# Exact float32 matmuls of the mixing and of lora B written as three passes of rounded parts, with high parts first and other banks for the last blocks

**Trace summary.** One profiled execution on the slowest core, in us unless ns is written; L12 is line 12 of the kernel. 1 busy time (PEld: TensorE's weight loads), 2 busy tenths in 40 slices (PEclk: granted clock), 3 DMA queues, 4 the chain that ended last, 5 costly groups with the idle time before them and its releaser, 6 DMA issues.

```text
span 134.5 us, 2826 instructions
## 1 busy us (share of the span) xinstructions
PE 123.2 (92%) x964; PEld 118.1 (88%) x964; DVE 100.8 (75%) x233; ACT 73.0 (54%) x137; POOL 80.0 (59%) x95
## 2 busy tenths in 40 slices
PE   6858988999999999999999999999999999999830
PEld 6757977999999999999999999999999999989610
DVE  2366949987995998779488958895897868856673
ACT  1926496666447727565177716691469356425430
POOL 6879368782361857738647682769076942683070
PEclk9999999999999999999999999999999999999996
DMA  3618504400500300202004020000100020002004
GB/s 84 182 30 242 210 9 134 125 6 17 163 9 7 81 11 12 76 4 80 10 4 157 0 78 5 0 0 30 55 0 0 0 83 0 0 0 78 0 0 156
DMA packets 9265, 7.19 MB, mean 53 GB/s; under 512 B 3555, under 2 KB 8483, under 8 KB 9252
## 3 DMA queue, kind: packets, MB, share of 16 engines
q1 hardware_dynamic: 8688, 6.89, 17.0%
q10 hardware_dynamic: 436, 0.07, 0.3%
q0 software_dynamic: 128, 0.07, 0.3%
HBM read 4.93 MB, written 2.10 MB: 52 GB/s over the span
## 4 chain that ended last, share of the span: by engine, by line
PE 81%; DMA 6%; DVE 3%; POOL 3%; issue 2%; ACT 1%; SPq 1%; DVEq 0%
PE ps_g L279 6%; PE ps_g L281 6%; PE ps_g L280 6%; PE ps_z L279 6%; PE ps_o L279 6%; PE ps_z L280 5%; PE ps_z L281 5%; PE ps_o L280 5%; PE ps_o L281 5%; DMA wout<-in_wout 5%; PE ps_y L419 4%; PE ps_h L314 4%; POOL wcond L1213 3%; PE ps_y L279 3%; PE ps_y L280 2%
## 5 line engine op out<-in xcount | busy, mean ns | idle before, releaser
L1250 POOL TENSOR_TENSOR gsilu<-gclip,gsig 128x512 f32<-128x512 f32 x16 | 20.6, 1289 | 24.7 <-ACT gsig L1021 24.6
L1254 POOL TENSOR_TENSOR o_lo<-o,o_hi 128x512 fp32r<-128x512 f32 x15 | 19.3, 1287 | 10.8 <-ACT o_hi L1031 10.7
L279 PE MATMUL ps_g<-xnt_hi,win_hi 128*128 128x256 f32 x66 | 19.5, 296 | 0.0
L1031 ACT CAST o_hi<-o 128x512 fp32r<-128x512 f32 x15 | 9.3, 620 | 18.0 <-DVE o L668 18.0
L281 PE MATMUL ps_g<-xnt_hi,win_lo 128*128 128x256 f32 x66 | 18.6, 282 | 0.0
L280 PE MATMUL ps_g<-xnt_lo,win_hi 128*128 128x256 f32 x66 | 18.6, 281 | 0.0
L279 PE MATMUL ps_z<-xnt_hi,win_hi 128*128 128x256 f32 x62 | 18.6, 300 | 0.0
L279 PE MATMUL ps_o<-wout_hi,o_hi 128*128 128x256 f32 x60 | 17.7, 295 | 0.0
L280 PE MATMUL ps_z<-xnt_lo,win_hi 128*128 128x256 f32 x62 | 17.5, 283 | 0.0
L281 PE MATMUL ps_z<-xnt_hi,win_lo 128*128 128x256 f32 x62 | 17.5, 282 | 0.0
L280 PE MATMUL ps_o<-wout_lo,o_hi 128*128 128x256 f32 x60 | 16.9, 281 | 0.0
(11 more groups left out here) (166 smaller groups left out, 364.4 us busy)
## 6 DMA issues: line engine op xcount, KB each, us to landing
xrow<-in_x SPq DMA_DIRECT2D x8, 256.0 KB, 2.8
out<-xrow SPq DMA_DIRECT2D x7, 256.0 KB, 2.2
win<-in_win SPq DMA_DIRECT2D x4, 256.0 KB, 4.1
wdiag<-in_wcond SPq DMA_DIRECT2D x48, 4.0 KB, 1.6
wout<-in_wout SPq DMA_DIRECT2D x1, 512.0 KB, 6.2
wc<-in_wc SPq DMA_DIRECT2D x1, 256.0 KB, 2.8
out<-xrow SPq DMA_DIRECT2D x2, 128.0 KB, 1.8
la<-in_la SPq DMA_DIRECT2D x1, 128.0 KB, 2.6
```

Of the source, the lines that this page charges most:

```text
L279: mm(dst, stat[0], mov[0], start=start, stop=False, **kw)
L1031: nc.scalar.copy(o_hi[:, p], o[:, p]).then_inc(ohi_done[p], 1)
L1250: nc.gpsimd.tensor_tensor(gsilu[:, p], gclip[:, p], gsig[:, p], ALU.mult).then_inc(gsilu_done[p], 1)
L1254: nc.gpsimd.tensor_tensor(o_lo[:, p], o[:, p], o_hi[:, p].bitcast(F32), ALU.subtract).then_inc(olo_done[p], 1)
```

**Starting point.**

- time, median of 3 runs: 136.51 us (136.44 to 136.9)
- profiled execution: 136.33 us, span 134.5 us
- TensorE busy: 123.2 us (92%)
- VectorE busy: 100.8 us (75%)
- GpSimd busy: 80.0 us (59%)
- ScalarE busy: 73.0 us (54%)
- share of TensorE in the chain that ended last: 81%

**Reference program.**

```python
# x (64, 32, 256); conditions, adapter_idx: one integer per batch entry
h  = einsum('bct,bcd->bdt', x, w_cond[conditions])        # mixing, 32 x 32 per batch entry
xn = layernorm(h) * gamma + beta
z, gate = split(einsum('bsd,ed->bse', xn, W_in))          # 2 x 512 columns
o  = z * sigmoid(clip(z)) * softmax(-dt) * silu(clip(gate))
x1 = x + einsum('bse,de->bsd', o, W_out) + h
y  = einsum('btd,od->bto', x1, W)                         # project
xa = einsum('btd,brd->btr', x1, A[adapter_idx])           # lora A, rank 16
y += einsum('btr,bor->bto', xa, Bm[adapter_idx]) * scalings[adapter_idx]   # lora B
q, in_scale = per_token_quant_int8(y)
out = x1 + float16((q @ weight.T) * in_scale * w_scale + bias)
```

**Modification.**

`mix` of blocks 2 to 7 and `lora_b` of blocks 0 to 5 become three passes each. Their rounded parts are made anew: high parts on ScalarE (`mix_high`, `xam_high`, `lb_high`), low parts on GpSimd (`mix_low`, `xam_low`, `lb_low`). `w_in`, `w_out` and the last block's `lora_a` issue the passes that need only the high part of the moving data first, and wait for the low part afterwards. The last blocks use other banks. The order of calls changes on all engines, and `finish_last` reads its product from PSUM.

```diff
             def mix(b):
-                pe.wait_ge(in_x[b], 16)
                 if b == 1:
+                    pe.wait_ge(in_x[b], 16)
                     pe.wait_ge(diag1_done, 1)
                 else:
-                    pe.wait_ge(in_wdiag[b], 16 * TILES * PER_TILE)
+                    pe.wait_ge(mixlo_done, 2 * (b - 1))
                     pe.wait_ge(xnlo_done, b - 1)
                 for t in range(TILES):
-                    last = mm(bank_h[:, t, :], wdiag[:, TILES * b + t, :], xrow[:, b, t, :], start=True, stop=True)
+                    if b == 1:
+                        last = mm(bank_h[:, t, :], wdiag[:, TILES * b + t, :], xrow[:, b, t, :],
+                                  start=True, stop=True)
+                    else:
+                        last = split_mm(bank_h[:, t, :], (wdiag_hi[:, b % 2, t, :], wdiag_lo[:, b % 2, t, :]),
+                                        (x_hi[:, b % 2, t, :], x_lo[:, b % 2, t, :]), True, True)
                 last.then_inc(h_ps, 1)
...
             def lora_b(b, n=0):
                 u = parts(b)[n]
                 if b == 0:
-                    pe.wait_ge(in_lb, 16)
-                pe.wait_ge(xam_done, b + 1 + n)
+                    pe.wait_ge(lblo_done, 1)
+                pe.wait_ge(xam_done if b >= EXACT else xamlo_done, b + 1 + n)
...
+                    else:
+                        last = split_mm(y_bank(b, u)[:, t, :], (xam_hi[:, rows], xam_lo[:, rows]),
+                                        (lb_hi[:, :], lb_lo[:, :]), False, True, skip_group_check=True)
...
             def w_in(part, b, p, half, c):
                 cut = slice(c * P, (c + 1) * P)
                 for k in range(KD):
-                    last = split_mm(part,
-                                    (win_hi[:, p, half, k, cut], win_lo[:, p, half, k, cut]),
-                                    (xnt_hi[:, b % 2, k, :], xnt_lo[:, b % 2, k, :]), k == 0, k == KD - 1)
+                    high_mm(part, (win_hi[:, p, half, k, cut], win_lo[:, p, half, k, cut]),
+                            (xnt_hi[:, b % 2, k, :],), k == 0)
+                if p == 0 and half == 0 and c == 0:
+                    if b == 0:
+                        pe.wait_ge(xnlo0_done, TILES)
+                    else:
+                        pe.wait_ge(xnlo_done, b)
+                for k in range(KD):
+                    last = mm(part, win_hi[:, p, half, k, cut], xnt_lo[:, b % 2, k, :], start=False,
+                              stop=k == KD - 1)
                 return last
...
# ScalarE
+            def xam_high(b):
+                if b > 0:
+                    act.wait_ge(y_ps, b)
+                act.wait_ge(xam_done, b + 1)
+                nc.scalar.copy(xam_hi[:, :], xam[:, :]).then_inc(xamhi_done, 1)
+
+            def mix_high(b):
+                if b > 3:
+                    act.wait_ge(h_ps, b - 2)
+                act.wait_ge(in_x[b], 16)
+                nc.scalar.copy(x_hi[:, b % 2], xrow[:, b]).then_inc(mixhi_done, 1)
+                act.wait_ge(in_wdiag[b], 16 * TILES * PER_TILE)
+                nc.scalar.copy(wdiag_hi[:, b % 2], wdiag[:, tiles_of(b), :]).then_inc(mixhi_done, 1)
...
# GpSimd
+            def xam_low(b):
+                pool.wait_ge(xamhi_done, b + 1)
+                nc.gpsimd.tensor_tensor(xam_lo[:, :], xam[:, :], xam_hi[:, :].bitcast(F32),
+                                        ALU.subtract).then_inc(xamlo_done, 1)
+
+            def mix_low(b):
+                pool.wait_ge(mixhi_done, 2 * (b - 1) - 1)
+                nc.gpsimd.tensor_tensor(x_lo[:, b % 2], xrow[:, b], x_hi[:, b % 2].bitcast(F32),
+                                        ALU.subtract).then_inc(mixlo_done, 1)
+                pool.wait_ge(mixhi_done, 2 * (b - 1))
+                nc.gpsimd.tensor_tensor(wdiag_lo[:, b % 2], wdiag[:, tiles_of(b), :], wdiag_hi[:, b % 2].bitcast(F32),
+                                        ALU.subtract).then_inc(mixlo_done, 1)
...
# GpSimd's order, block 3 and 4
+            finish(1)
             gate_silu(3, 1)
-            finish(1)
+            xam_low(2)
+            mix_low(5)
             o_low(3, 1)
...
# banks of the last block
             def a_bank(b, u):
-                return bank_g[u.start] if b == LAST else bank_a
+                return bank_g[1] if b == LAST and u.start == 1 else bank_a
+
+            def xa_bank(b, u):
+                return (bank_o, bank_h)[u.start] if b == LAST else bank_a
...
# TensorE's order at the end
             project(5)
+            w_in_gate(7, 0)
+            w_in_gate(7, 1)
             lora_b(5)
-            w_in_gate(7, 0)
             w_in_z(7, 0)
-            w_in_gate(7, 1)
+            w_in_z(7, 1)
             q_transpose(5)
             w_out(6, 1)
-            w_in_z(7, 1)
+            ffn(5)
             x1_transpose(6)
-            ffn(5)
             w_out(7, 0)
+            w_out(7, 1)
             lora_a(6)
             project(6)
-            w_out(7, 1)
             x1_transpose(7, 0)
```

More of the change, by code:

```diff
@@ L20 @@
 EARLY = 2 * TILES
+EXACT = 6
 ADAPTERS, RANK = 8, 16
@@ L66, in build @@
         wdiag = sb("wdiag", [P, NT, P])
+        wdiag_hi = sb("wdiag_hi", [P, 2, TILES, P], F32R)
+        wdiag_lo = sb("wdiag_lo", [P, 2, TILES, P], F32R)
+        x_hi = sb("x_hi", [P, 2, TILES, D], F32R)
+        x_lo = sb("x_lo", [P, 2, TILES, D], F32R)
         adapt = sb("adapt", [P, BATCH], I32)
@@ L95, in build @@
         lb = sb("lb", [P, D])
+        lb_hi = sb("lb_hi", [P, D], F32R)
+        lb_lo = sb("lb_lo", [P, D], F32R)
         wq8 = sb("wq8", [P, KD, D // 4], I32)
@@ L127, in build @@
         xam = sb("xam", [P, N])
+        xam_hi = sb("xam_hi", [P, N], F32R)
+        xam_lo = sb("xam_lo", [P, N], F32R)
         ymax = sb("ymax", [P, NT])
@@ L179, in build @@
         o_used = sem("o_used")
+        mixhi_done, mixlo_done = sem("mixhi_done"), sem("mixlo_done")
+        lbhi_done, lblo_done, xamhi_done, xamlo_done = (
+            sem("lbhi_done"), sem("lblo_done"), sem("xamhi_done"), sem("xamlo_done"))
         x1_done, x1t_ps, x1hi_done, x1lo_done = (
@@ L219, in a_bank @@
         def a_bank(b, u):
-            return bank_g[u.start] if b == LAST else bank_a
+            return bank_g[1] if b == LAST and u.start == 1 else bank_a
+        def xa_bank(b, u):
+            return (bank_o, bank_h)[u.start] if b == LAST else bank_a
         def y_bank(b, u):
-            return bank_z[u.start] if b == LAST else bank_y
+            if b == LAST:
+                return bank_z[u.start]
+            return bank_g[0] if b == LAST - 1 else bank_y
         block = ctx.enter_context(nc.Block())
@@ L230, in row, with conditioning @@
                 return t_in[name].rearrange("(a d) -> a d", a=1)
-            def conditioning(b):
-                for n in range(b * TILES * PER_TILE, (b + 1) * TILES * PER_TILE):
+            def conditioning(b, first=0, stop=TILES * PER_TILE):
+                for n in range(b * TILES * PER_TILE + first, b * TILES * PER_TILE + stop):
                     of = sp.value_load(state[0:1, n:n + 1], min_val=0, max_val=STATES - 1)
@@ L243, in _ @@
             sp.dma_start(win[:, 0, 1], t_in["win"][:, 0, 1]).then_inc(in_win[0][1], 16)
+            sp.wait_ge(zeroed, 1)
+            sp.wait_ge(state_done, 1)
+            conditioning(2, 0, 2)
             sp.wait_ge(gathered, 1)
@@ L276, in _, with high_mm @@
             mm = nc.tensor.matmul
+            def high_mm(dst, stat, mov, start, **kw):
+                mm(dst, stat[0], mov[0], start=start, stop=False, **kw)
+                return mm(dst, stat[-1], mov[-1], start=False, stop=False, **kw)
             def split_mm(dst, stat, mov, start, stop, **kw):
@@ L361, in w_out_part, with w_out_low @@
                 first = w == 0 and (t == 0 or b == LAST)
-                return split_mm(o_bank(b, t), (o_hi[:, p, c, rows], o_lo[:, p, c, rows]),
-                                (wout_hi[:, w, :], wout_lo[:, w, :]), first, last_one, skip_group_check=True)
+                high_mm(o_bank(b, t), (o_hi[:, p, c, rows],), (wout_hi[:, w, :], wout_lo[:, w, :]), first,
+                        skip_group_check=True)
+            def w_out_low(b, w, t):
+                rows = slice(t * P, (t + 1) * P)
+                return mm(o_bank(b, t), o_lo[:, w // 2, w % 2, rows], wout_hi[:, w, :], start=False,
+                          stop=w == CHUNKS - 1, skip_group_check=True)
             def w_out(b, p):
@@ L369, in w_out @@
                     pe.wait_ge(x1_done, b)
-                pe.wait_ge(olo_done[p], b + 1)
+                pe.wait_ge(ohi_done[p], b + 1)
                 for w in (2 * p, 2 * p + 1):
                     if w % 2 and halved(b, p):
-                        pe.wait_ge(olo_done[p], b + 2)
+                        pe.wait_ge(ohi_done[p], b + 2)
                     for t in range(TILES):
-                        last = w_out_part(b, w, t, w == CHUNKS - 1)
-                        if w == CHUNKS - 1 and (b == LAST or t == TILES - 1):
```

(241 more changed lines are left out.)

31 lines of the change are left out of this document (14 added, 17 removed).

**Effect.** Change in run time: +0.9%.

The changed kernel takes 137.95 us, the median of 14 runs (136.81 to 138.65); the kernel before took 136.57 us on the same chip (136.18 to 136.95). The medians are 1.4 us apart; the ratio, 1.009 with a 95% interval of 1.0065 to 1.0115, makes it 1.2 us slower. The profiled execution took 137.22 us, with a span of 135.4 us.

A forecast was written before the change was run, and what follows sets the result against it. The prediction took TensorE to bound the kernel. Savings of 1.7 us from passes, 0.5 us at the end and 0.3 us at the head, less 0.5 us for GpSimd waits, gave 2.0 us: 134.5 us, range 132.4 to 136.7.

The forecast's parts named there:

- The saving of the passes: Lora B and mixing on TensorE, steady blocks: twelve passes, 1.44 us, replace 1.72 us; 0.28 us less per block, 1.7 us in all.
- the reordered end: End of TensorE's list: last output product ahead of block 6's lora A and projection fills idle time, 0.5 us won.
- the earlier high passes at the head: Head of the kernel: high passes that start earlier win 0.3 us.
- 0.5 us for new waits on GpSimd: Deducted from the gain: new waits on GpSimd, whose work would rise to about 12.2 of 15 us, cost 0.5 us.
- work beside the path: Steady blocks: three added copies and subtractions per block, 1.2 us more on ScalarE and 2.6 us on GpSimd, off the path.
- The rival named: Lora B waits 0.5 us in six blocks behind GpSimd's gate product, ends win nothing: about 137.8 us; slower given 0.17.

**Why the prediction was wrong.**

The prediction said 134.5 us, 2 us faster; the kernel took 137.95 us and became 1.2 us slower (ratio 1.009).

**The main cause.** Three of the new copies, of the mixing weights of blocks 2, 3 and 4, stand in ScalarE's list ahead of work that TensorE waits for, and read weights whose loads have not landed. ScalarE works in order, so its list stops: 3.54 us at block 3 and 0.80 us at block 4 in the changed kernel's trace, after which TensorE stood idle for 1.75 and 0.43 us. With the splitting of these three blocks alone undone, the kernel took 135.16 us, 1.1 us less than before; with these three blocks alone split, 139.13 us, 2.8 us more than before (2.4 to 4.1 us by the interval of the ratio). So the three copies decide between faster and slower. Taken against the kernel with nothing split (0.1 us above before), and with 0.4 us added for the three blocks' own saving, they cost 2.8 - 0.1 + 0.4 = 3.1 us. From the changed kernel it is 1.2 + 1.1 + 0.4 = 2.7 us.

**The saving of the passes was right.** The prediction took 0.28 us for each block in which lora B and the mixing change, 1.7 us in all. The changed trace shows 1.42 us for twelve passes where four float32 matmuls took 1.72 us, so 0.30 us. From lora B to lora B a steady block takes 13.90 us, against 14.22 us in the kernel that has the new order and nothing split. By time, nine of the twelve splits (six of the mixing, six of lora B), those without the three harmful ones, are worth 0.1 + 1.1 = 1.2 us against the kernel with none, or 0.13 us each and 1.6 us for all twelve. The Trainium skill, FP8 and Floating Point Precision, section TensorE Precision Notes, says that true float32 is four passes. The trace comes near it: 1.72 us for four matmuls is 0.43 us each, or 3.6 of the passes of 0.12 us.

**The new order won nothing, where the prediction took 0.8 us from it.** It took 0.5 us from the reordered end and 0.3 us from the earlier high passes at the head. With new order, new banks and high parts first, but nothing split, the kernel took 136.44 us, against 136.36 us before (ratio 1.0008, 0.9977 to 1.004). By its trace the head did win: the transposes of block 2 start at 31.10 us, before at 31.62 us. But each steady block is about 0.13 us longer (14.22 against 14.09 us), which the prediction put at nothing, so of the passes' 0.3 us a block only 0.19 us was a gain on the kernel before. At the end, the last product starts 26.66 us after block 7's transposes, before 26.32 us, and what comes behind it is shorter by 0.38 us: the end as a whole is worth nothing. Much of the 0.13 us stands at lora A: in block 3 of the changed kernel its first two passes start 0.09 and 0.10 us later than passes of 0.12 us would, before 0.00 and 0.04 us. Why is not shown.

**The step that failed** is the deduction of "0.5 us for new waits on GpSimd". It looked for the cost where the most work was added, in GpSimd's busy time, which rose from 80.0 to 96.6 us without holding TensorE in the steady blocks, and it counted the new copies on ScalarE only as work beside the path. That work was sized well (ScalarE 6.7 us more, forecast 1.2 us in each of six blocks). The wait was on ScalarE all the same, about 3 us in place of the 0.5 us, and came from when its new reads could start. The rows for it were in the trace before: SyncE's queue takes 8.31 us to issue the eight loads of block 3, from 23.94 us on, and their only reader then was TensorE at 36.68 us. A copy that has to come ahead of the mixing moves that deadline forward by as much as its place in ScalarE's list does, here to 28 us. The prediction has no term for it. The Trainium skill, Perfetto Trace Analysis, section What "DMA-bound" means, lists the issuing engine's sequencer as a limit of its own beside the DMA engines. The trace agrees in that SyncE's queue was taken up for 8.30 us by eight loads of 4 KB, while the DMA engines were busy for a mean share of 0.23 (20 to 30 us) and 0.22 (30 to 45 us); in the chain that ended last more of the queue's time went to reading the addresses (8% of the span) than to the issues (7%).

**The rival named was the wrong one, though its time came close.** It had lora B waiting for its mask, copy and subtraction through GpSimd, and 137.8 us, 0.15 us from what was measured; that is luck. Lora B's parts are all made in the kernel that took 135.16 us, so they are not the cost.

The sum, by the runs: 1.6 us saved by the passes, about 3 us lost to the held list, 0.1 us at order and banks. That is about 1.5 us slower; the ratio gives 1.2 us, the medians 1.4 us.

Still open: how the 3 us divide over the three blocks. With the copies of block 3 alone moved behind the waiting work, the time stayed at 137.62 us, and its trace shows blocks 2 and 4 holding the list; neither was taken away by itself. The traces point to block 4: in the three kernels whose traces have its hold (the changed one, the one with block 3's copies moved and the one with these three blocks alone split), the copy of its weights starts as its weights land (42.37, 42.44 and 42.75 us), and the transposes of block 0's quantised rows follow at 43.84, 43.91 and 44.22 us, whatever the holds before it were; with nothing split they start at 41.64 us. Loading these weights earlier was not tried.

**What to carry to other kernels.**

When a change gives an engine a new read of loaded data, compare the place of that read in the engine's list with the time at which the load lands, from the timeline of the issuing queue; a load that was in time for its old reader can be late for the new one. On an engine that works in order the price is not the copy but all that stands behind it (0.19 us of copying cost 3.5 us here), and busy shares don't show it. If several such waits stand in a row, removing one can show nothing (137.62 us here, with one of three gone), so test them together, and test the counterpart too. A new order of calls has a price of its own: measure it without the rest of the change.

**What the runs showed of the hardware.**

Loads of 4 KB that were issued at nearly the same time landed at different times. In the changed kernel the last issue for block 2's weights ended at 17.30 us, and ScalarE's copy read them at 19.03 us without a wait, so they had landed within 1.7 us. In the kernel with block 3's copy moved the last issue ended at 17.59 us, and the copy stood 1.82 us, until 20.68 us, 3.1 us after it. Why is open. The changed kernel's times also spread more: 136.81 to 138.65 us, against 136.18 to 136.95 us.

The first mixing ran slow in the changed kernel: TensorE idled for 2.14 us ahead of it, the granted clock is 0.87 over the first 10 us, down to half (1.2 of 2.4 GHz) in one slice of the page, and the first gate product started 0.66 us later than before (14.56 against 13.90 us). By the transposes of block 0's x1 it was 0.48 us behind the kernel with the same order and nothing split (31.15 against 30.67 us). TensorE then stood 1.75 us for ScalarE's held list in any case, so no cost in time is shown for it.
